# Stack copies by side, another order of VectorE's steps, a normalisation on ScalarE and h kept in DRAM

### Which function is being tuned?

```python
h = patches(x) @ W                                     # 64 images, 196 tokens each, 768 -> 256
h = h + attention(layernorm(h))                        # 16 heads of 16; q, k rotated in their second halves; causal
h = h + gelu(layernorm(h) @ bin(w1).T + b1) @ bin(w2).T + b2

def attention(x):
    q, k, v = up(x @ Wq_down), up(x @ Wk_down), up(x @ Wv_down)    # through a latent of 64 for each head
    q, k = concat(q_c, rope(q_e)), concat(k_c, rope(k_e))
    att = softmax(where(causal, q @ k.T / 4, -inf))
    return (att @ v) @ Wc
def bin(w): return mean(abs(w), axis=1) * sign(w)
```

### Which lines change?

Six things change. The stack copies are ordered by side, q's 12 first and then k's, each part waited for by side. On ScalarE, a copy of the unrotated half of q and of k from PSUM makes its first bf16 part (plain_done), and VectorE casts the rotated half only. On VectorE, divide stands before finish, and the third part of k (last_part(n, 1)) behind the statistics of the second layer norm. The first layer norm's normalisation is done by ScalarE as rstd * h + shift0 behind the gelus, with shift0 = -mean * rstd from VectorE. h goes to a DRAM tensor h_kept and back into h_now by two copies of SyncE, in place of ScalarE's two copies. The start of the program follows the same order. The core of the diff:

```diff
@@ -255,8 +255,9 @@
     x_raw, x_hi, x_lo = w["x_raw"], w["x_hi"], w["x_lo"]
 
     table_probe = sb("table_probe", [Q, 1])
-    h_new, h_next, h_now, h1 = (sb("h_new", [Q, TILES, D]), sb("h_next", [Q, TILES, D]),
-                                sb("h_now", [Q, TILES, D]), sb("h1", [Q, TILES, D]))
+    h_new, h_now, h1 = sb("h_new", [Q, TILES, D]), sb("h_now", [Q, TILES, D]), sb("h1", [Q, TILES, D])
+    h_kept = nc.dram_tensor("h_kept", (CHUNKS, Q, TILES, D), FP32).ap()
+    shift0 = sb("shift0", [Q, TILES])
     stats = [sb(f"stats{i}", [Q, TILES, 6]) for i in range(2)]
     moments = [sb(f"moments{i}", [Q, TILES, 2]) for i in range(2)]
     shifted = [sb(f"shifted{i}", [Q, TILES]) for i in range(2)]
@@ -421,17 +424,36 @@
                 sp.wait_ge(far_done.sem, value0)
             if there(c):
                 sp.wait_ge(near_done.sem, value1)
-            for i, made in enumerate((part0_done, part1_done, part2_done)):
-                value = known(sp, made.all(n))
-                sp.wait_ge(const_done.sem, CONSTS)
-                sp.wait_ge(made.sem, value)
-                for r, (of_q, of_k) in enumerate(COMBOS):
-                    for side, stack, of in ((0, q_stack, of_q), (1, k_stack, of_k)):
-                        if of != i:
+            for side, stack in ((0, q_stack), (1, k_stack)):
+                for i, made in enumerate((part0_done, part1_done, part2_done)):
+                    value = known(sp, made.count(n, side + 1))
+                    plain = known(sp, plain_done.count(n, side + 1))
+                    sp.wait_ge(const_done.sem, CONSTS)
+                    sp.wait_ge(made.sem, value)
+                    sp.wait_ge(plain_done.sem, plain)
+                    for r in range(len(COMBOS)):
+                        if COMBOS[r][side] != i:
                             continue
                         for rotary in range(2):
                             rows = slice(rotary * DR * len(COMBOS) + r, (rotary + 1) * DR * len(COMBOS), len(COMBOS))
                             sp.dma_start(stack[rows, :, :], part[i][:, 2 * side + rotary, :]).then_inc(stack_loaded.sem, 16)
+
+        def store_h(m):
+            dst = h_kept[m] if isinstance(m, int) else h_kept[bass.ds(sp.snap(m), 1)].rearrange("a q t d -> (a q) t d")
+            value = known(sp, h_ready.all(m))
+            sp.wait_ge(const_done.sem, CONSTS)
+            sp.wait_ge(h_ready.sem, value)
+            sp.dma_start(dst, h_new[:, :, :]).then_inc(h_stored.sem, 16)
+
+        def load_h(b):
+            src = h_kept[b] if isinstance(b, int) else h_kept[bass.ds(sp.snap(b), 1)].rearrange("a q t d -> (a q) t d")
+            value = known(sp, h_stored.all(b))
+            added = known(sp, h1_ready.all(b - 1)) if there(b - 1) else 0
+            sp.wait_ge(const_done.sem, CONSTS)
+            sp.wait_ge(h_stored.sem, value)
+            if there(b - 1):
+                sp.wait_ge(h1_ready.sem, added)
+            sp.dma_start(h_now[:, :, :], src).then_inc(h_loaded.sem, 16)
 
         def store(b):
             dst = (w["y_out"][b] if isinstance(b, int) else w["y_out"][bass.ds(sp.snap(b), 1)].rearrange("a t p d -> (a t) p d"))
@@ -447,16 +469,22 @@
                 spread_shares(c - 1)
             if attend:
                 load_guard(c)
+            if ffn:
+                load_h(c - 1)
             if late:
                 store(c - 2)
             if front:
                 load_stack(c + 1, c)
             if attend:
                 load_y(c)
+            if tok:
+                store_h(c + 2)
 
         load_x(1, 0)
+        store_h(0)
         load_x(2, 1)
         load_stack(0, -1)
+        store_h(1)
         body(0, ffn=False, late=False)
         body(1, late=False)
         body(2)
@@ -806,22 +834,17 @@
             if u == 0 and there(n - 1):
 
                 act.wait_ge(xn_done[0].sem, xn_done[0].all(n - 1))
-                act.wait_ge(in_next.sem, in_next.all(n - 1))
+                act.wait_ge(h_stored.sem, h_stored.all(n - 1))
             act.copy(h_new[:, 2 * u:2 * u + 2, :].rearrange("q t d -> q (t d)"),
                      dense[u][0:Q, 0:2 * D]).then_inc(h_ready.sem, 1)
 
-        def move_to_next(n):
-            act.wait_ge(h_ready.sem, h_ready.all(n))
+        def normalise_front(n):
+            act.wait_ge(shift_done.sem, shift_done.all(n))
             if there(n - 1):
-                act.wait_ge(in_now.sem, in_now.all(n - 1))
-            act.copy(h_next[:, :, :], h_new[:, :, :]).then_inc(in_next.sem, 1)
-
-        def move_to_now(c):
-            act.wait_ge(in_next.sem, in_next.all(c))
-
-            if there(c - 1):
-                act.wait_ge(h1_ready.sem, h1_ready.all(c - 1))
-            act.copy(h_now[:, :, :], h_next[:, :, :]).then_inc(in_now.sem, 1)
+                act.wait_ge(turn_done[0].sem, turn_done[0].all(n - 1))
+            for t in range(TILES):
+                ins = act.activation(xn0[:, t, :], h_new[:, t, :], ACT.Identity, bias=shift0[:, t:t + 1], scale=rstd[0][:, t:t + 1])
+            ins.then_inc(xn_done[0].sem, 1)
 
         def split_turned(i, n):
             if i == 0:
@@ -842,6 +865,9 @@
             if m == 0:
                 if there(n - 1):
                     act.wait_ge(part2_done.sem, part2_done.all(n - 1))
+                    act.wait_ge(stack_loaded.sem, stack_loaded.all(n - 1))
+            if m % 2 == 0:
+                act.copy(part[0][:, m, :], qk_banks[m % 2][:, 0:N]).then_inc(plain_done.sem, 1)
             act.copy(qk[:, m, :], qk_banks[m % 2][:, 0:N]).then_inc(qk_ready.sem, 1)
 
         def keep_v(n, image):
@@ -924,9 +950,6 @@
                     load_table(ACT.Gelu)
                 keep_sums(c, QUADS - 2)
                 keep_sums(c, QUADS - 1)
-                move_to_now(c)
-            if front:
-                move_to_next(n)
             if tok:
                 keep_h(m, 0)
                 keep_h(m, 1)
@@ -938,19 +961,22 @@
                 keep_v(n, 1)
             if ffn:
                 gelus(b)
+            if tok:
+                normalise_front(m)
 
         keep_h(0, 0)
         keep_h(0, 1)
+        normalise_front(0)
         split_x(1)
         split_turned(0, 0)
         act.wait_ge(const_done.sem, const_done.count(0, CONSTS))
         for k in range(4):
             keep_qk(0, k)
-        move_to_next(0)
         keep_h(1, 0)
         keep_h(1, 1)
         keep_v(0, 0)
         keep_v(0, 1)
+        normalise_front(1)
         body(0, ffn=False, late=False)
         body(1, late=False)
         body(2)
@@ -982,17 +1008,23 @@
                 dve.wait_ge(rstd_done[i].sem, rstd_done[i].all(n - 1))
             dve.tensor_scalar(shifted[i][:, :], moments[i][:, :, 1], EPS, None, ALU.add).then_inc(shifted_done[i].sem, 1)
 
-        def normalise(i, n, h):
-            dve.wait_ge(rstd_done[i].sem, rstd_done[i].all(n))
+        def normalise(n):
+            dve.wait_ge(rstd_done[1].sem, rstd_done[1].all(n))
 
             if there(n - 1):
-                dve.wait_ge(turn_done[i].sem, turn_done[i].all(n - 1))
-            if i == 1 and there(n - 1):
+                dve.wait_ge(turn_done[1].sem, turn_done[1].all(n - 1))
                 dve.wait_ge(down_turned.sem, down_turned.all(n - 1))
             for t in range(TILES):
-                ins = dve.tensor_scalar(xn[i][:, t, :], h[:, t, :], moments[i][:, t, 0:1], rstd[i][:, t:t + 1],
+                ins = dve.tensor_scalar(xn[1][:, t, :], h1[:, t, :], moments[1][:, t, 0:1], rstd[1][:, t:t + 1],
                                         ALU.subtract, ALU.mult)
-            ins.then_inc(xn_done[i].sem, 1)
+            ins.then_inc(xn_done[1].sem, 1)
+
+        def shift_front(n):
+            dve.wait_ge(rstd_done[0].sem, rstd_done[0].all(n))
+            if there(n - 1):
+                dve.wait_ge(xn_done[0].sem, xn_done[0].all(n - 1))
+            dve.scalar_tensor_tensor(out=shift0[:, :], in0=moments[0][:, :, 0], scalar=-1.0, in1=rstd[0][:, :],
+                                     op0=ALU.mult, op1=ALU.mult).then_inc(shift_done.sem, 1)
 
         def split_turned(i, n):
             for k in range(KD):
@@ -1000,7 +1032,7 @@
                 dve.tensor_tensor(xn_lo[i][:, k, :], turn_banks[i][k][:, 0:N], seen(xn_hi[i][:, k, :]), ALU.subtract).then_inc(xn_lo_done[i].sem, 1)
 
         def residual(b):
-            dve.wait_ge(in_now.sem, in_now.all(b))
+            dve.wait_ge(h_loaded.sem, h_loaded.all(b))
 
             if there(b - 1):
                 dve.wait_ge(out_stored.sem, out_stored.all(b - 1))
@@ -1067,11 +1099,15 @@
             if side == 0:
                 if there(n - 1):
                     dve.wait_ge(stack_loaded.sem, stack_loaded.all(n - 1))
-            dve.tensor_copy(part[0][:, at, :], qk[:, at, :]).then_inc(part0_done.sem, 1)
+            dve.tensor_copy(part[0][:, 2 * side + 1, :], qk[:, 2 * side + 1, :]).then_inc(part0_done.sem, 1)
+            dve.wait_ge(plain_done.sem, plain_done.count(n, side + 1))
```

(31 more changed lines are left out.)

### What does the profiler show before the change?

One profiled execution on the slowest core, in us unless ns is written; L12 is line 12 of the kernel. 1 busy time (PEld: TensorE's weight loads), 2 busy tenths in 40 slices (PEclk: granted clock), 3 DMA queues, 4 the chain that ended last, 5 costly groups with the idle time before them and its releaser, 6 DMA issues.

```text
span 1894.3 us, 49096 instructions
## 1 busy us (share of the span) xinstructions
PE 1674.9 (88%) x16544; PEld 1515.6 (80%) x16544; DVE 1586.1 (84%) x3270; ACT 977.8 (52%) x1917; POOL 616.1 (33%) x647
## 2 busy tenths in 40 slices
PE   5668999999999999999999999999999999999774
PEld 5657888888888888888888888888888888888664
DVE  5667888889888988898899888988988888889853
ACT  0223556555545665555556655555665455555541
POOL 1223234333323442333234333322443333232210
PEclk9878999999999999999999999999999999999987
DMA  5223333232333323223333232233323223322201
GB/s 193 73 64 90 105 96 93 73 89 79 91 104 95 94 77 96 80 81 98 104 92 90 79 92 82 83 104 104 88 77 94 86 78 96 104 70 72 75 25 32
DMA packets 163663, 165.57 MB, mean 87 GB/s; under 512 B 30910, under 2 KB 158496, under 8 KB 158752
## 3 DMA queue, kind: packets, MB, share of 16 engines
q1 hardware_dynamic: 163616, 164.94, 29.7%
HBM read 59.31 MB, written 13.65 MB: 39 GB/s over the span
## 4 chain that ended last, share of the span: by engine, by line
DVE 25%; SPq 25%; PE 21%; DMA 16%; issue 9%; ACT 1%; DVEq 0%; POOL 0%; POOLq 0%; ACTq 0%
SPq L434 22%; DMA g<-shares 7%; PE dense L698 6%; DMA k_stack<-part 5%; DMA shares<-sums 4%; DVE qk L1061 4%; DVE turned L1057 3%; DVE part L1070 3%; DVE part L1076 2%; PE score L582 2%; DVE qk L1072 2%; PE far L582 2%; DVE part L1074 2%; SPq L412 2%; DVE qk L1056 2%
## 5 line engine op out<-in xcount | busy, mean ns | idle before, releaser
L1205 POOL TENSOR_SCALAR_AFFINE_SELECT e_far<-e_far 128x512 f32<-128x512 f32 x256 | 184.9, 722 | 623.0 <-ACT e_far L863 622.0
L495 PE MATMUL dense<-tok_hi,x_hi 128*98 128x256 f32 x768 | 223.4, 291 | 29.9 <-DVE h L1010 20.3
L1197 POOL TENSOR_TENSOR x_lo<-x_raw,x_hi 128x1176 fp32r<-128x1176 f32 x62 | 173.3, 2815 | 223.4 <-ACT x_hi L802 223.4
L1025 DVE TENSOR_REDUCE negmax<-score 98x2 f32<-98x392 f32 (+1 forms) x384 | 202.4, 554 | 30.8 <-PE score L582 29.8
L495 PE MATMUL dense<-tok_hi,x_lo 128*98 128x256 f32 x768 | 217.1, 283 | 0.0
L495 PE MATMUL dense<-tok_lo,x_hi 128*98 128x256 f32 x768 | 216.8, 282 | 0.0
L698 PE MATMUL dense<-g_hi,sign 128*128 128x392 f32 x512 | 215.9, 422 | 0.2
L1025 DVE TENSOR_REDUCE negmax<-far 98x2 f32<-98x392 f32 (+1 forms) x384 | 201.4, 558 | 10.5 <-PE far L582 6.8
L863 ACT ACTIVATE e_far<-far 128x392 f32<-128x392 f32 x352 | 166.3, 501 | 82.1 <-PE far L614 82.1
L1211 POOL TENSOR_SCALAR_AFFINE_SELECT e_near<-e_near 68x272 f32<-68x272 f32 x256 | 203.9, 796 | 0.0
L873 ACT ACTIVATE xn<-dense,b,alpha 128x392 f32<-128x392 f32 x64 | 43.3, 677 | 284.2 <-PE dense L698 284.2
(11 more groups left out here) (168 smaller groups left out, 5006.6 us busy)
## 6 DMA issues: line engine op xcount, KB each, us to landing
x_raw<-x_in SPq DMA_DIRECT2D x32, 1176.0 KB, 5.3
q_stack<-part SPq DMA_DIRECT2D x384, 98.0 KB
k_stack<-part SPq DMA_DIRECT2D x384, 98.0 KB
g<-o_sums SPq DMA_DIRECT2D x256, 49.0 KB, 2.2
g<-shares SPq DMA_DIRECT2D x128, 98.0 KB
y_out<-h SPq DMA_DIRECT2D x32, 392.0 KB
sums<-o_sums SPq DMA_DIRECT2D x128, 6.1 KB, 1.9
q_stack<-guard SPq DMA_DIRECT2D x96, 12.2 KB, 2.7
```

The costliest lines, as they stand in the source:

```text
L495: mm = pe.matmul(dense[t // 2][0:Q, (t % 2) * D:(t % 2 + 1) * D], a[:, k, t * Q:(t + 1) * Q], b[:, k, :], start=(i == 0), stop=(i == len(s ...
L1025: dve.tensor_reduce(negmax[:, heads, 2 * image + qt], max_banks[f % 4][0:Q, 0:count * keys].rearrange("q (h k) -> q h k", h=count), AX.X, ...
L1197: pool.tensor_tensor(x_lo[:, at, :], x_raw[:, at, :], seen(x_hi[:, at, :]), ALU.subtract).then_inc(x_lo_done.sem, 1)
L1205: pool.affine_select(out=tile, in_=tile, compare_op=ALU.is_ge, fill=0.0, base=0, pattern=[[0, 4], [1, P]], channel_multiplier=-1).then_inc ...
```

### How long did it take before?

| what | value |
|---|---|
| time, median of 3 runs | 1892.31 us (1890.21 to 1894.03) |
| span of the profiled execution (its own time) | 1894.3 us |
| TensorE matmul busy | 1674.9 us, 88% |
| TensorE weight load busy | 1515.6 us, 80% |
| VectorE busy | 1586.1 us, 84% |
| ScalarE busy | 977.8 us, 52% |
| GpSimd busy | 616.1 us, 33% |
| mean granted TensorE clock | 0.971 |
| share of SyncE's issues of the stack copies (line 434) in the chain that ended last | 22% |

### What happened to the run time?

Slower: a run takes 8.5% more time than it did.

The changed kernel takes 2053.68 us (median of 4 runs, 2053.43 to 2054.9) where the kernel before took 1891.26 us beside it: 1.0852 times as long, 95% interval 1.0836 to 1.0869. 162 us slower, where 52 us faster was forecast.

The account below looks back on a forecast made before the run. TensorE, at work 50.4 of a chunk's 54 us, was taken as nearly the bound, its idle time to be won: 1.3 + 1.0 - 0.5, about 1.8 us for each of 29 chunks, 52 us; 1892 - 52 = 1840 us, range 1818 to 1872.

Parts of the forecast that it names:

- Now 1.3 us of it stand behind the division: VectorE: division now precedes the final sum of 1.29 us; still 0.6 us or more of VectorE's gain was to be left.
- term of -0.5 us: SyncE: ScalarE's added normalising delays the next x split and may hold back the denominators' copies by half a microsecond.
- The copies of h through DRAM: SyncE's copies of h to DRAM and back: small, with tens of microseconds to land; no cost counted.
- The normalisation on ScalarE: ScalarE behind the gelus: gains about 1.5 us of normalising, loses two copies of 1.05 us; delays the next x split.
- The part that may have been right: TensorE's idle time: 1.3 us at the stack copies and 1.0 us before the first residual sum were to go.
- the copies by side: Stack copies on SyncE: q's leave when the near scores are done, the last lands about 3 us earlier; TensorE gains 1.3 us.
- the lighter VectorE: VectorE: residual sum about 1.9 us earlier; with earlier scores, most of TensorE's 1.0 us wait for it goes.
- The opposite case: x split behind normalising delays x load and denominators; division first passes 2 us or more to every chunk: about 1905 us; slower 0.05.

### Why was the prediction wrong?

The forecast was 52 us faster, 1840 us; the changed kernel took 2053.68 us against 1891.26 us, 162 us slower (ratio 1.0852, 1.0836 to 1.0869).

**The main cause.** On VectorE the change puts the division of y by the softmax sums ahead of the final residual sum. The division needs denominators that travel through DRAM; the final sum frees the PSUM bank that TensorE's next tokens (the matmuls that make h of a later chunk) need. So TensorE now waits 5.3 us in every chunk. And in SyncE's queue a load of x of 1176 KB stands ahead of the 24.5 KB copy of the softmax sums, which lands only behind it. It takes both. With the order of before and everything else changed the kernel took 1902.18 us (1.0064 times the kernel before); with the new order kept and only the x load moved behind the denominators' copies it took 1879.98 us. Together they cost 162 us. The new order put on the kernel before, where the x load also stands ahead of the sums but the denominators come after some 11 us instead of 14.0, cost 79 us (1969.26 against 1890.1). So about half of the loss is the order with the denominators as they were, and the other half that the rest of the change makes them 2.8 us later.

**The ledger of a chunk.** A chunk grew from 54.5 to 60.4 us, 5.9 us; the 162 us are 27 to 28 times that. TensorE's new wait for the final sum is 5.3 us. Coming back from it at 1.2 GHz, it is also slower: it is busy 2.0 us more for a chunk, 52.3 us (1040.00 of 1200 us, times 60.4) instead of 50.3 (1108.65 of 1200, times 54.5). A new wait of 0.6 us for row maxima comes to it, and 1.9 us of old waits are gone. 5.3 + 2.0 + 0.6 - 1.9 = 6.0 us.

**The step that failed.** "Now 1.3 us of it stand behind the division": the forecast counted the swap of division and final sum as 1.3 us of VectorE's work moved, and gave it no wait of TensorE for the final sum; measured, that wait is 5.3 us. It added up the work of VectorE's steps, and did not ask who waits for the step that was put behind. The final sum was waited for by TensorE, in the middle of its chunk; behind the division it inherits the whole journey of the denominators. The loop to be summed was: from a chunk's first token matmul to the reciprocal of the softmax sums 43 us, reciprocal to denominators 11.2 us, division and split 2.6 us, first half of the final sum 0.7 us, and then the next chunk's tokens, together 57.5 us, which is more than the 54.5 us of the chunk. All four stood in the trace of the kernel before, and the kernel before with the new order ran at that: (1481.8 - 332.1) / 20 = 57.5 us for a chunk (old waits fell away there and a lower clock made up for them). With the denominators of the changed kernel, 14.0 us, the loop gives 60.3 us, and its chunk took 60.4. This loop alone, summed beforehand, would have turned the forecast to slower.

**The late denominators.** The forecast's term of -0.5 us, "may hold back the copies of the denominators by half a microsecond", was too small; it was 2.8 us (14.0 instead of 11.2). The copy of the sums was issued 0.6 us behind the reciprocal, as said, but its way was also 2 us longer (5.86 instead of 3.85), since it lands when the x load ahead of it has: 0.2 us behind it in the kernel before (x at 934.7, sums at 934.9) and in the changed one (1008.5 and 1008.7); by the medians it is 0.2 us in both, and also with h moved by ScalarE again and with the normalisation back on VectorE. In the changed kernel x left 0.6 us ahead of the sums instead of 1.9, and took 6.3 us instead of 5.5. With x moved behind them, the sums landed in 1.7 us. The Trainium skill, "DMA: Bandwidth & Descriptors", section "Queues, rings and completion order", says that on each DMA engine the descriptors of a ring are taken in order and that a copy's semaphore write lands only after every earlier write of that engine; the traces agree, with the 0.2 us above.

**The copies of h through DRAM** were called small, with tens of microseconds to land. They have them, but they go through the same queue as the x load: with h moved by ScalarE again the x load landed in 5.2 us instead of 6.3, the denominators came 1.4 us sooner, and the kernel took 2001.34 us, 52 us less than with all of the change.

**The normalisation on ScalarE** was in the forecast as what delays x. It is not the culprit: back on VectorE, the kernel took 2081.77 us (one run), 28 us more, and the x load left 0.6 us ahead of the sums as in the changed kernel, because SyncE had the eight copies of y (the attention's output before its division) and the store of h to issue first. On ScalarE it takes 2.06 us where 1.5 was forecast.

**The part that may have been right, and its size.** With both orders mended (final sum first, x load behind the denominators' copies) TensorE's waits for the stack copies (1.14 us) and for the first residual sum (0.80 us) are gone, and the kernel took 1866.03 us, 0.9874 times the kernel before (0.9852 to 0.9896), a gain of 25 us and not 52. Of the 1.9 us, 0.6 us came back as waits for row maxima and 0.3 us as waits for the guard rows. The chunk went from 54.5 to 53.6 us, (1449.6 - 324) / 21. That the copies by side took away the first wait and the lighter VectorE the second is likely but not shown: neither was tested by itself, and the wait for the stack copies also went when the kernel before merely got the new order. Nor are the 25 us the forecast's alone, since the x load moved as well. On the kernel before that move wasn't tested; its division stood idle for the denominators 8.1 us in 22 chunks, so by an estimate from that it could give 0.4 us a chunk.

**The opposite case** in the forecast named the right mechanism, division first and denominators held back by x in the queue, and gave it 2 us or more for a chunk, 1905 us; slower had a chance of 0.05. Both number and chance were too small: the mechanism cost 5.9 us for a chunk.

Still open: how much of the 162 us each of the six changes would give back when taken out last. Only the two orders, h in DRAM and the normalisation were taken out one at a time, and they don't add up (151, 174 and 52 us less, 28 us more), since the three that help shorten the same wait of TensorE.

### What carries over to other kernels?

When two steps of one engine change places, write down for each who waits for it and what it waits for. A step that another engine waits for, put behind a step that waits for a DMA, hands that engine the whole transfer; sum that loop and hold it against the present period. In a DMA queue, look at what stands ahead of a small copy that something waits for: a bulk load with time to spare goes behind it.

### What did the runs show of the hardware?

- A 24.5 KB copy issued 0.6 to 1.9 us after a 1176 KB load on the same queue landed only behind that load (0.2 us behind it at 934.9 us before the change and at 1008.7 us after it). It took 3.6 to 7.6 us by the medians of the kernels with the load ahead, and 1.7 us with the load behind it. The load itself then took 9.0 us instead of 6.3, and nothing waited for it.
- With a 392 KB store issued 1.5 us ahead of it the 1176 KB load landed in 6.3 us, against 5.2 us in the run without the copies of h through DRAM. In the run with the first normalisation back on VectorE the store stood 1.15 us ahead and the load took 8.0 us; that the spacing is the reason isn't shown. The same store 1.6 us ahead of the small copy alone did not hold that up (1.7 us).
- Behind each of the changed kernel's 19 waits of 4.9 to 6.5 us TensorE was at 1.2 GHz, and some 3 us of token matmuls followed each other at 0.21 us instead of 0.12. Behind the waits of 2.4 to 3.8 us of the kernel before with the division first, 18 of 21 had at least some matmuls at 0.21 us; after three, of 2.37, 2.62 and 2.76 us, the granted clock stayed at 1.00. Behind 21 waits of 0.2 to 1.3 us, in the changed kernel with the x load moved, the tokens never slowed; behind one of 2.68 us there they did in part. So moving one load in the queue was worth 174 us: a chunk took 54.2 us ((1459.5 - 322.1) / 21) instead of 60.4, of which 4.4 us are TensorE's wait for the final sum (0.9 instead of 5.3) and the larger part of the rest is clock.
